# Masked cross attention: weights folded per head, three rounded products in place of fp32, one pipeline over all pairs of heads

## What was changed

The query and key weights are multiplied into one 256 x 128 matrix per head, and the value and output weights into one 128 x 256 matrix per head, once at the start of the stage. The context itself then serves as keys and as values. Every operand of the later products is kept as a rounded part and a remainder, and each product is three fp32r products. The rounded part is written by ScalarE, the remainder by VectorE. The layernorm of all 8 tiles comes first; one sequence of steps runs over all 64 units of the 4 sequences, with the query projection of a pair four steps ahead of its scores and the output projection, now accumulated pair by pair in one bank, eleven steps after. Score banks are three instead of four, and the queries, the value products and the output have one bank each. The weights Wq, Wk and Wv arrive transposed. Of the lines removed the diff shows only the number of units and the call; the others stand in the listing above.

```diff
-                sp.dma_start(m.wk[:, :, :].rearrange("p a n -> p (a n)"), d["L1_xattn_Wk"]).then_inc(m.s_d_weights, 16)
-                sp.dma_start(m.wv[:, :, :].rearrange("p a n -> p (a n)"), d["L1_xattn_Wv"]).then_inc(m.s_d_weights, 16)
-                sp.dma_start(m.wq[:], rows(d["L1_xattn_Wq"])).then_inc(m.s_d_weights, 16)
+                for buf, name in ((m.wk, "L1_xattn_Wk"), (m.wv, "L1_xattn_Wv"), (m.wq, "L1_xattn_Wq")):
+                    w_dn = d[name].rearrange("(h p) n -> p h n", p=P)
+                    flat = buf[:, :, :].rearrange("p a n -> p (a n)").rearrange("p (h n) -> p h n", n=d[name].shape[1])
+                    sp.dma_start(flat, w_dn).then_inc(m.s_d_weights, 16)
...
+D_SCORE_BANKS = (0, 1, 6)
...
-    UNITS = D_KV * TPB
+    UNITS = BATCH * D_KV * TPB
+    PAIRS = BATCH * D_KV
...
+    NB = len(D_SCORE_BANKS)
+    PSLOTS = 6
+    AT_Q, AT_Q_OUT, AT_TURN, AT_VALUES, AT_O_OUT, AT_PROJECT, AT_ADD = -4, -3, 5, 8, 9, 11, 12
+    FIRST, END = AT_Q, UNITS + AT_ADD
...
+        h = m.inner
+        hT = t.sb("d_hT", [P, 2, KD, TOK], F32R)
+        to_q = t.sb("d_to_q", [P, 2, KD, D_HEADS, CTX], F32R)
+        to_out = t.sb("d_to_out", [P, 2, D_HEADS, DIM], F32R)
+        keys = t.sb("d_keys", [P, 2, 2, SEQ], F32R)
+        vals = t.sb("d_vals", [P, 2, 2, TPB, CTX], F32R)
...
+        probT = t.sb("d_probT", [P, 3, 2, TPB, GQ, SEQ], F32R)
...
+        TRANS, VALS, QS, Y = (2, 3), 4, 5, 7
+        FOLDS = 4 * KD
...
+        def score(u):
+            return ps[:, D_SCORE_BANKS[u % NB], :]
+        def at_pair(s, lag):
+            j, r = divmod(s - lag, TPB)
+            return j if r == 0 and 0 <= j < PAIRS else None
...
                 pe.wait_ge(m.s_d_weights, 64)
+                for n in range(D_KV + FOLDS):
+                    if n >= 8:
+                        pe.wait_ge(s_w_rest, n - 7)
+                    if n < D_KV:
+                        mm = pe.matmul(ps[:, n % 8, :], wvT[:, n, :], m.wo[:, GQ * n:GQ * n + GQ, :].rearrange("p a n -> p (a n)"),
+                                       start=True, stop=True)
                     else:
+                        k, g = divmod(n - D_KV, 4)
+                        for a in range(4):
+                            mm = pe.matmul(ps[:, n % 8, a * CTX:(a + 1) * CTX], wqT[:, 4 * g + a, k * P:(k + 1) * P],
+                                           wkT[:, (4 * g + a) // GQ, :], start=True, stop=True)
+                    mm.then_inc(s_w_ps, 1)
+                for g in range(TILES // 2):
+                    pe.wait_ge(s_w_rest, D_KV + g + 1)
+                    pe.wait_ge(ln.done, 2 * g + 2)
+                    for k in range(KD):
+                        for i in range(2):
+                            tr = pe.transpose(ps[:, g, (k * 2 + i) * P:(k * 2 + i + 1) * P], h[:, 2 * g + i, k * P:(k + 1) * P], ident)
+                    tr.then_inc(s_hT_ps, 1)
...
+                def project_q(j):
+                    b = j // D_KV
+                    if j == 0:
+                        pe.wait_ge(s_w_rest, D_KV + FOLDS)
+                    if j % D_KV == 0:
+                        pe.wait_ge(s_hT_rest, b + 1)
+                    pe.wait_ge(s_q_rest, j)
+                    for a in range(GQ):
+                        for k in range(KD):
+                            mm = split_matmul(pe, ps[:, QS, a * SEQ:(a + 1) * SEQ],
+                                              [to_q[:, r, k, j % D_KV * GQ + a, :] for r in range(2)],
+                                              [hT[:, r, k, b * SEQ:(b + 1) * SEQ] for r in range(2)], k == 0, k == KD - 1)
+                    mm.then_inc(s_q_ps, 1)
+                def scores(u):
+                    j, i = divmod(u, TPB)
+                    b = j // D_KV
+                    if u >= NB:
+                        pe.wait_ge(s_exp, 2 * (u - NB + 1))
+                    else:
+                        pe.wait_ge(s_mask_bf, 2)
+                        pe.wait_ge(s_hT_rest, TILES // 2)
+                    pe.matmul(score(u).rearrange("p (a n) -> p a n", a=GQ), m.row0[:, :],
+                              mask_bf[:, b:b + 1, :].to_broadcast([P, GQ, SEQ]), start=True, stop=False)
+                    pe.wait_ge(s_q_rest, j + 1)
+                    pe.wait_ge(s_c_rest, b + 1)
+                    for a in range(GQ):
+                        mm = split_matmul(pe, score(u)[:, a * SEQ:(a + 1) * SEQ],
+                                          [q[:, j % D_KV * GQ + a, i * P:(i + 1) * P] for q in qT],
+                                          [keys[:, b % 2, r, :] for r in range(2)], False, a == GQ - 1)
+                    mm.then_inc(s_score, 1)
...
+                def turn(u):
+                    pe.wait_ge(s_prob, u + 1)
+                    if u >= 2:
+                        pe.wait_ge(s_probT_rest, u - 1)
...
+                        for a in range(GQ):
+                            tr = pe.transpose(ps[:, TRANS[u % 2], (k * GQ + a) * P:(k * GQ + a + 1) * P],
+                                              prob[:, u % PSLOTS, a, k * P:(k + 1) * P], ident)
+                    tr.then_inc(s_probT_ps, 1)
...
+                def values(j):
+                    b = j // D_KV
+                    pe.wait_ge(s_probT_rest, TPB * j + TPB)
+                    pe.wait_ge(s_o_rest, j)
+                    for k in range(TPB):
+                        mm = split_matmul(pe, ps[:, VALS, :], [vals[:, b % 2, r, k, :] for r in range(2)],
+                                          [probT[:, j % 3, r, k, :, :].rearrange("p a n -> p (a n)") for r in range(2)],
+                                          k == 0, k == TPB - 1)
                     mm.then_inc(s_pv, 1)
...
+                def project_out(j):
+                    b, r = divmod(j, D_KV)
+                    if r == 0:
+                        if b == 0:
+                            pe.wait_ge(s_zero, 1)
+                        pe.wait_ge(s_x, b)
+                        pe.matmul(ps[:, Y, :].rearrange("p (a n) -> p a n", n=P), zero_bf[:, :],
+                                  m.ident_bf[:, :].unsqueeze(1).to_broadcast([P, BANK // P, P]), start=True, stop=False)
+                    pe.wait_ge(s_o_rest, j + 1)
                     for i in range(TPB):
+                        for a in range(GQ):
+                            mm = split_matmul(pe, ps[:, Y, i * DIM:(i + 1) * DIM],
+                                              [q[:, r * GQ + a, i * P:(i + 1) * P] for q in qT],
+                                              [to_out[:, part, r * GQ + a, :] for part in range(2)], False,
+                                              r == D_KV - 1 and i == TPB - 1 and a == GQ - 1)
+                    if r == D_KV - 1:
+                        mm.then_inc(s_y, 1)
...
+                for s in range(FIRST, END):
+                    j = at_pair(s, AT_Q)
+                    if j is not None:
+                        project_q(j)
+                    if 0 <= s < UNITS:
+                        scores(s)
+                    if 0 <= s - AT_TURN < UNITS:
+                        turn(s - AT_TURN)
+                    j = at_pair(s, AT_VALUES)
+                    if j is not None:
+                        values(j)
+                    j = at_pair(s, AT_PROJECT)
+                    if j is not None:
+                        project_out(j)
...
...
+                for n in range(D_KV + FOLDS):
+                    act.wait_ge(s_w_ps, n + 1)
+                    act.activation(folded(n)[0], ps[:, n % 8, :], ACT.Copy, scale=1.0 if n < D_KV else SCALE).then_inc(s_w, 1)
+                for g in range(TILES // 2):
+                    act.wait_ge(s_hT_ps, g + 1)
+                    act.activation(hT[:, 0, :, 2 * g * P:(2 * g + 2) * P], ps[:, g, :].rearrange("p (k n) -> p k n", k=KD), ACT.Copy)\
+                       .then_inc(s_hT, 1)
...
+                for s in range(FIRST, END):
+                    if 0 <= s < UNITS:
+                        act.wait_ge(s_nmax, s + 1)
+                        if s >= PSLOTS:
+                            act.wait_ge(s_probT_ps, s - PSLOTS + 1)
+                        for a in range(GQ):
+                            act.activation(prob[:, s % PSLOTS, a, :], score(s)[:, a * SEQ:(a + 1) * SEQ], ACT.Exp,
+                                           bias=nmax[:, s, a:a + 1], accum_out=total[:, s, a:a + 1]).then_inc(s_exp, 1)
+                    j = at_pair(s, AT_Q_OUT)
+                    if j is not None:
+                        act.wait_ge(s_q_ps, j + 1)
+                        act.activation(of_pair(j)[0], ps[:, QS, :], ACT.Copy).then_inc(s_q, 1)
+                    u = s - AT_TURN
+                    if 0 <= u < UNITS:
+                        j, i = divmod(u, TPB)
+                        act.wait_ge(s_probT_ps, u + 1)
+                        if j >= 3 and i == 0:
+                            act.wait_ge(s_pv, j - 2)
+                        act.activation(probT[:, j % 3, 0, :, :, i * P:(i + 1) * P],
```

(158 more changed lines are left out.)

67 lines of the change are left out of this document (15 added, 52 removed).

## The program it belongs to

```python
# N_HEADS 16, N_KV_HEADS 8, HEAD_DIM 128, GROUPS 2
q = (text_hidden @ Wq).reshape(B, T_text, N_HEADS, HEAD_DIM).transpose(0, 2, 1, 3)
k = (vision_tokens @ Wk).reshape(B, T_vis, N_KV_HEADS, HEAD_DIM).transpose(0, 2, 1, 3)
v = (vision_tokens @ Wv).reshape(B, T_vis, N_KV_HEADS, HEAD_DIM).transpose(0, 2, 1, 3)
k, v = jnp.repeat(k, GROUPS, axis=1), jnp.repeat(v, GROUPS, axis=1)
scores = jnp.einsum('bhtd,bhsd->bhts', q, k) / scale
scores = jnp.where(mask, scores, -jnp.inf)
attn = jnp.nan_to_num(jax.nn.softmax(scores, axis=-1), nan=0.0)
out = jnp.einsum('bhts,bhsd->bhtd', attn, v)
return out.transpose(0, 2, 1, 3).reshape(B, T_text, N_HEADS * HEAD_DIM) @ Wo
```

## Where the time went without the edit

| | |
|---|---|
| time, median of 3 runs | 1484.55 us (1482.17 to 1486.47) |
| the profiled execution's own time | 1491.43 us |
| its span in the profile | 1489.6 us |
| TensorE busy | 1348.2 us (91%) |
| TensorE weight loads busy | 1011.2 us (68%) |
| VectorE busy | 697.6 us (47%) |
| ScalarE busy | 601.2 us (40%) |
| GpSimd busy | 531.0 us (36%) |
| mean granted TensorE clock | 0.957 of full speed |

### Its profile

The page is one execution under the profiler, slowest core; times in us unless marked ns, Lnnn a source line. Parts: engine busy times, 40 slices in busy tenths (PEclk is TensorE's granted clock), DMA queues, the critical chain, the costliest instruction groups (busy, mean ns, idle before and its releaser), DMA issues. The chain is left out here.

```text
span 1489.6 us, 21526 instructions
## 1 busy us (share of the span) xinstructions
PE 1348.2 (91%) x7072; PEld 1011.2 (68%) x7072; DVE 697.6 (47%) x1630; ACT 601.2 (40%) x1534; POOL 531.0 (36%) x501
## 2 busy tenths in 40 slices
PE   4679986998998999968999999799999997999997
PEld 3556653565564665667888888677777676878885
DVE  3356644564644835645333333352525253733335
ACT  2646651452533625513444343252524241334332
POOL 1320003543424525414555454040403030455544
PEclk8989997999999999969999999899999999899999
DMA  6011101000000000041111110000000000244332
GB/s 216 1 39 33 33 13 44 1 2 0 0 0 0 0 0 0 0 162 43 42 42 57 48 42 1 5 1 0 0 0 0 0 0 32 65 127 123 100 96 84
DMA packets 38658, 54.08 MB, mean 36 GB/s; under 512 B 6576, under 2 KB 30896, under 8 KB 38096
## 3 DMA queue, kind: packets, MB, share of 16 engines
q1 hardware_dynamic: 38608, 53.44, 11.9%
HBM read 48.05 MB, written 1.18 MB: 33 GB/s over the span
## 5 line engine op out<-in xcount | busy, mean ns | idle before, releaser
L115 PE MATMUL ps<-c_hT,c_w_parts 128*128 128x512 f32 x768 | 181.8, 393 | 0.6 <-DVEq L1233 0.6
L115 PEld LDWEIGHTS ps<-c_hT,c_w_parts 128*128 128x128 f32 x768 | 143.6, 190 | 29.2 <-issue 0.7
L115 PE MATMUL ps<-e_hT,e_up 128*128 128x512 f32 x576 | 140.7, 397 | 0.1
L1035 POOL TENSOR_TENSOR b_prob<-b_prob,b_inv 128x256 f32<-128x256 f32 (+1 forms) x128 | 104.6, 826 | 100.5 <-DVE b_inv L956 100.5
L1006 ACT ACTIVATE b_prob<-ps,b_nmax 128x128 f32<-128x128 f32 (+1 forms) x256 | 105.4, 420 | 72.9 <-DVE b_nmax L951 72.9
L1289 POOL TENSOR_TENSOR c_act<-c_hidden,c_act 128x512 fp32r<-128x512 f32 x64 | 81.6, 1295 | 134.0 <-ACT c_act L1190 134.0
L115 PEld LDWEIGHTS ps<-e_hT,e_up 128*128 128x128 f32 x576 | 109.7, 191 | 25.0 <-DVE e_hidden L1770 0.5
L1531 POOL TENSOR_TENSOR d_prob<-d_prob,d_inv 128x512 f32<-128x512 f32 x64 | 66.5, 1040 | 144.8 <-DVE d_inv L1510 143.8
L882 PE MATMUL ps<-b_kz,b_qT 128*128 128x256 f32 (+1 forms) x256 | 115.5, 537 | 2.9 <-ACT b_qT L996 2.9
L684 DVE TENSOR_REDUCE a_nmax<-ps 128x2 fp32r<-128x512 f32 x128 | 81.6, 685 | 59.0 <-PE ps L570 58.7
L115 PE MATMUL ps<-c_w_parts,c_act 128*128 128x256 f32 x768 | 97.3, 282 | 5.6 <-DVE c_gate L1058 4.6
(11 more groups left out here) (300 smaller groups left out, 2646.0 us busy)
## 6 DMA issues: line engine op xcount, KB each, us to landing
c_w<-in_L_ffn_w SPq DMA_DIRECT2D x48, 256.0 KB, 3.3
e_raw<-in_e_blocks SPq DMA_DIRECT2D x24, 384.0 KB, 3.6
e_spread<-e_weights SPq DMA_DIRECT2D x16, 384.0 KB, 4.4
a_kz<-a_kT SPq DMA_DIRECT2D x128, 32.0 KB, 1.9
e_spread<-e_weights SPq DMA_DIRECT2D x16, 256.0 KB, 4.5
wq<-in_L_ffn_wq SPq DMA_DIRECT2D x1, 2048.0 KB, 11.3
wo<-in_L_ffn_wo SPq DMA_DIRECT2D x1, 2048.0 KB, 16.4
wq<-in_L_xattn_Wq SPq DMA_DIRECT2D x1, 2048.0 KB, 9.3
```

Of the source, the lines that this page charges most:

```text
L115: mm = pe.matmul(out, lhsT[a], rhs[b], start=start and n == 0, stop=stop and n == len(terms) - 1)
L1035: pool.tensor_tensor(p, p, inv[:, u, :].unsqueeze(2).to_broadcast([P, 2, keys]), ALU.mult).then_inc(s_prob, 1)
```

## Measured

The edit cost 0.71% of the run time.

The changed kernel takes 1495.32 us (median of 5 runs, 1493.47 to 1497.44), the kernel before 1484.55 us (1482.17 to 1487.07). The ratio is 1.0071, with a 95% interval of 1.0053 to 1.0090: slower by 0.7%, where 1447 us was forecast.

A forecast was written before the change was run, and what follows sets the result against it. TensorE was taken as the bound, with the VectorE-ScalarE exchange close behind; start 27 + pairs 237 + drain 12 = 276 us for the stage, 37 us sooner, so 1447 us predicted, range 1434 to 1468 us.

The forecast's parts named there:

- TensorE is the limit before, with fp32 products at 0.46 us per 256 columns: Third stage before the change: TensorE bounds about 313 us; each fp32 product is two passes of 0.228 us.
- Three rounded products bring a pair to 7.1 us of TensorE: Third stage, per pair: 36 x 0.125 + 6 x 0.22 + 0.44 masks + about 0.8 transposes; 32 pairs make 226 us.
- The exchange of VectorE and ScalarE is a second limit of 7.0 us: Third stage, per pair: 2.9 us a unit plus 1.2 us of copies every second unit, plus hand-overs; 7.4 us taken.
- The sentence on the slower side: Third stage: hand-overs don't overlap with single query and value banks; pair 9.2 us, stage 333 us, kernel 1505 us; chance 0.05.
- 27 us ahead of the first scores: Stage start: folds, mask, layernorm statistics, 16 evictions, normalization and four splits of hT take roughly 27 us.
- 12 us of drain: Stage end: the pipeline drains in about 12 us.
- The forecast of 276 us for the stage: Third stage: 27 + 237 + 12 = 276 us from its start, 37 us sooner than before.
- the forecast 237: Third stage, all pairs between start and drain: 7.4 us a pair, 237 us in all.

## Review

### Why the prediction was wrong

The main cause of the outcome is a ring of waits through three engines, closed by the order in which TensorE is given its work and by the single PSUM bank of the queries. A pair of heads is two units, one in an even and one in an odd step of the program order. In each even step TensorE's query projection stands ahead of that step's scores. It needs the bank that VectorE's remainder of the previous pair frees, and that remainder comes only after the two units of exchange between VectorE and ScalarE that follow the previous scores. A pair of heads therefore takes 8.55 us, although TensorE has 7.0 us of work in it. With the two statements swapped, and nothing else, the kernel took 1453.67 us (ratio to the kernel before 0.980) and a pair 7.52 us; with two query banks and the order left, 1436.63 us (0.968) and 7.01 us. The changed kernel took 1495.32 us (1.0071).

Point by point:

- *TensorE is the limit before, with fp32 products at 0.46 us per 256 columns.* Right as to the limit: the old stage has TensorE busy for 298.8 of the 308.4 us from 946 to 1254.4 us. The price is a little high: the two recorded matmuls of a product start 0.216 us apart, so it is 0.43 us; dividing the 5.01 us of 22 matmuls by their number counts the end of the last one too.
- *Three rounded products bring a pair to 7.1 us of TensorE.* Right: with two query banks, where the wait is gone, the pairs came every 7.01 us.
- *The exchange of VectorE and ScalarE is a second limit of 7.0 us, and next to TensorE's 7.1 a pair takes 7.4 us.* This step failed. Both sums are right in size, and with two query banks both limits were met at 7.01 us. But the step treats them as limits side by side, of which the larger counts. In the changed kernel they share one ring: between the query remainder and the next maximum lie 1.54 us of projection and 1.13 us of mask and scores on TensorE, while VectorE and ScalarE can do nothing of the next unit. With the 5.89 us that the remainder and the exchange of two units take, the ring adds to 8.56 us, and the clock's falls made the mean longer still. The sentence on the slower side came near it: it named the single query and value banks and put a pair at 9.2 us with no overlap at all, but as the unlikely case (chance of slower 0.05). The query bank alone, with part of the work overlapping, was enough. The order of the statements in the diff shows it: whatever stands ahead of the scores in TensorE's order, with a wait of its own, delays everything that follows them.
- *The clock stays as it was.* Not said, but assumed, and wrong. The granted clock was 0.76 between 980 and 1000 us and 0.91 between 1100 and 1120, where it was 1.00 before, and single pairs took up to 10.4 us. The falls came with the longer waits of TensorE: 2.6 to 4.1 us in the first pairs, 1.9 us at the change from one sequence to the next. In the pairs between, with 1.28 us of waiting each, the clock stayed at 1.00. With the waits filled by unused matmuls the clock was 1.00 from 980 to 1240 us and first to last reduction took 265.8 instead of 274.8 us.
- *27 us ahead of the first scores, 12 us of drain.* 31.7 and 20.6 us. The first three projections run one after another through the one bank before any score, the second and third at 2.9 us each and a clock of 0.50 (958.8 to 963.1 us). The very same start took 28.5 us in the kernel with fewer output products, where the clock stayed at 1.00 there, so 3.2 of the 4.7 us are the clock; with two query banks it was 25.5 us. The drain was under-sized, at full clock: the last pairs still pass one by one through transposes, values, the single value bank and the output projection.

The forecast of 276 us for the stage missed the measured 327.1 by 51 us: 4.7 at the start, 28.8 by the ring (265.8 us from first to last maximum with the clock held, less the forecast 237), 9.0 by the clock between them and 8.6 in the drain. The 237 us were a cautious figure: with two query banks the same stretch took 216.3 us, as the first pairs, which have no values or output yet, come faster than the rest.

The rounding gained nothing here. With fp32 products in the new pipeline, and without VectorE's remainders, the kernel took 1476.60 us (0.995) and a pair 8.63 us, with TensorE waiting only about 0.3 us in it. The cheaper products took an undisturbed pair from 8.63 to 8.55 us only, and the kernel was 19 us slower with them: from first to last maximum it took 274.8 us against 260.4, of which the clock is 9.0, and to the first maximum 31.7 us against 25.9. The folding and the single pipeline were not measured by themselves; with fp32 products the stage took 307.4 us, against 313.6 before.

Two rivals fell in the runs. If TensorE's total work set the pace, the kernel with two thirds of the output projection's products left out should have been 31 us faster than the changed kernel; it was 29 us slower. And the one with fp32 products, which has over 1 us more of TensorE's work in a pair, was 19 us faster. If the exchange of VectorE and ScalarE set it alone, neither the swap nor the second bank could have helped. The clock alone is not the cause either: with it held at 1.00 from 980 to 1240 us in the changed kernel the pairs still took 8.55 us.

The Trainium skill states, in Perfetto Trace Analysis, section Optimization Strategy, that a gap repeating for a stretch of the kernel on the engine that should be saturated can mean too little SBUF or PSUM for the next tile. The trace agrees: the 1.28 us gap repeats in every undisturbed pair, and a second query bank removed it. The order of the work counts as much here: the swap of two statements brought the gap down to 0.2 us with the banks as they were.

### What to carry to other kernels

When several engines work in program order, don't compare the sums of the engines alone: walk one period from a hand-over back to the same hand-over, and add what lies between on every engine. A single-buffered bank whose release comes late in the period must not gate work that stands ahead of the critical product in the same queue; put the critical product first, or spend a bank on it even if it must be taken from a place that has three. And cheaper matmuls help only while TensorE is the limit; once it waits, each saving is turned into idle time, and idle time can cost clock.

### What the runs showed of the hardware that was not expected

Less work made TensorE slower. Leaving out about 1.0 us of matmuls per pair, two thirds of the output projection's, lengthened its wait to 2.2 us, the granted clock was 0.84 (a mixture of its two levels, 2.4 and 1.2 GHz) from 980 to 1240 us, and a pair took 10.08 instead of 8.55 us. Nine unused bf16 matmuls in the wait brought back a clock of 0.99 and 8.55 us, 38 us in all. The Trainium skill says in TensorE: Matmul & The Clock Gate, section What's actually happening, that "the default state is throttled, and activity releases the throttle"; these two kernels show it, 0.84 without the added activity and 0.99 with it.

Ring and clock together also make the cost uneven: in one execution of the changed kernel a pair takes 8.55 us in one place and 10.04 us in another, with the same instructions. The dearer one followed a wait of 1.94 us and ran partly at a granted clock of 0.66, the cheaper ones wait 1.28 us and run at 1.00.
